# Stage 3 reads the unshifted half of its rows from their tile; one key product of the last group moves from VectorE to GpSimd; the first transfers are issued in another order

### Which function is being tuned?

```python
x = x + _L0_attn_ref(_layernorm(x), ...)   # stage 1: kv and w are cumulative sums along the sequence
x = x + _L0_ffn_ref(_layernorm(x), ...)    # two layers, stages 2 and 3 of each
x = x + _L1_attn_ref(_layernorm(x), ...)   # stage 4
x = x + _L1_ffn_ref(_layernorm(x), ...)    # stage 5

def shift_token(t):                        # in _L0_ffn_ref
    t1, t2 = jnp.split(t, 2, axis=-1)
    t2 = jnp.pad(t2, ((0, 0), (1, 0), (0, 0)))[:, :-1]
    return jnp.concatenate([t1, t2], axis=-1)

    x = x + o @ wo                         # end of stage 2
    h = shift_token(x)                     # stage 3
    mu = h.mean(-1, keepdims=True)
    var = h.var(-1, keepdims=True)
    h = (h - mu) / jnp.sqrt(var + 1e-05) * lg + lb
    h = h @ w1 + b1
    a, g = jnp.split(h, 2, axis=-1)
    h = a * jax.nn.gelu(g, approximate=False)
    x = x + h @ w2 + b2

    scores = q @ k.swapaxes(-2, -1) * scale    # stage 4: 16 heads by 16 heads for each position
    attn = jax.nn.softmax(scores, axis=-1)
    o = (attn @ v).swapaxes(1, 2).reshape(B, S, dim)
```

### What was edited?

There are three edits. In stage 3 the transfer that copied the unshifted half of the rows to `hs` is gone; statistics and normalisation read that half from `F1`, so that the normalisation is done in two operations of 128 columns where one of 256 stood. In the last group of stage 4 key product 5 is made by GpSimd as in the other groups, and no longer by VectorE. At the start TensorE waits for the first weight alone, the other two are waited for at their first use, tiles 4 to 7 of x are issued between the first four carries, and the mask after them.

```diff
-RING_D = (("q", 2, 0), ("q", 4, 0), ("q", 5, 0), ("q", 6, 0), ("q", 7, 0), ("q", 0, -1))
+RING_D = (("q", 2, 0), ("q", 4, 0), ("q", 6, 0), ("q", 7, 0), ("q", 0, -1))
-LAST_D = (0, 2, 4, 5, 6, 7)
+LAST_D = (0, 2, 4, 6, 7)
...
-            for dst, src in ((s1_wqkv, io["s1_wqkv"]), (s1_wug, io["s1_wug"]), (s1_wo, io["s1_wo"])):
+            sp.dma_start(s1_wqkv, io["s1_wqkv"]).then_inc(w1_q, 16)
+            for dst, src in ((s1_wug, io["s1_wug"]), (s1_wo, io["s1_wo"])):
                 sp.dma_start(dst, src).then_inc(w1_in, 16)
-            for t in range(1, T):
+
+            def tile_in(t):
                 sp.wait_ge(x_in, 16 * t)
                 sp.dma_start(X[:, t], xt[:, t]).then_inc(x_in, 16)
-            sp.dma_start(mask, io["mask"]).then_inc(c_rot, 16)
+
+            for t in range(1, T - B):
+                tile_in(t)
...
             def stage3(l, t):
...
-                sp.dma_start(hs[:, :, 0:P], F1[:, t, :, 0:P]).then_inc(s3_in, 16)
                 sp.dma_start(hs[1:P, :, P:D], F1[0:P - 1, t, :, P:D]).then_inc(s3_in, 16)
...
             for s in range(B):
                 carry(0, s)
+                tile_in(T - B + s)
+            sp.dma_start(mask, io["mask"]).then_inc(c_rot, 16)
             attention_weights(0)
...
-            pe.wait_ge(w1_in, 48)
+            pe.wait_ge(w1_q, 16)
...
+                    if isinstance(t, int) and y == (0, 0):
+                        pe.wait_ge(w1_in, 32)
...
+            def shifted(t, s, k):
+                return hs[:, s, P:D] if k else F1[:, t, s, 0:P]
             def norm3(l, t):
-                dve.wait_ge(s3_in, (t + l * T) * 96 + 96)
+                dve.wait_ge(s3_in, (t + l * T) * 80 + 80)
                 for s in range(B):
                     for k in range(2):
-                        i = dve.bn_stats(st3[:, s, 6 * k:6 * k + 6], hs[:, s, k * P:(k + 1) * P])
+                        i = dve.bn_stats(st3[:, s, 6 * k:6 * k + 6], shifted(t, s, k))
...
                 for s in range(B):
-                    i = dve.tensor_scalar(s3_hn[:, s], hs[:, s], mv3[:, s, 0:1], rs3[:, s, 1:2], ALU.subtract, ALU.mult)
+                    for k in range(2):
+                        i = dve.tensor_scalar(s3_hn[:, s, k * P:(k + 1) * P], shifted(t, s, k), mv3[:, s, 0:1],
+                                              rs3[:, s, 1:2], ALU.subtract, ALU.mult)
...
                 keys(n, 4)                 # VectorE's list of a group
                 max4(n, 2)
                 sub4(n, 2)
-                if n == GROUPS - 1:
-                    keys(n, 5)
...
                 products(n, 2)             # GpSimd's list of a group
-                if n < GROUPS - 1:
-                    keys(n, 5)
+                keys(n, 5)
                 products(n, 3)
```

More of the change, by code:

```diff
@@ L234, in build @@
         c_in, c_pool, c_rot, x_in, w1_in = sem("c_in"), sem("c_pool"), sem("c_rot"), sem("x_in"), sem("w1_in")
+        w1_q = sem("w1_q")
         (s1_st_ok, s1_mv_ok, s1_ve, s1_rs_ok, s1_hn_ok, s1_xh, s1_hps, s1_hT_ok, s1_qkv) = (
```

### Where does the old version spend its time?

How to read it: one execution, slowest core, us unless ns; L and a number is a source line. 1 busy time by engine, 2 the same in 40 slices (tenths; PEclk the granted TensorE clock), 3 DMA queues, 4 the chain that set the end, 5 groups by cost and what they waited for, 6 DMA issues and landing times.

```text
span 2440.7 us, 36368 instructions
## 1 busy us (share of the span) xinstructions
PE 2313.9 (95%) x10980; PEld 1466.0 (60%) x10980; DVE 1717.7 (70%) x3195; ACT 1032.4 (42%) x2703; POOL 1573.4 (64%) x1349
## 2 busy tenths in 40 slices
PE   7999899999988999899999988999999999689998
PEld 3555466666665555466666665555655555356665
DVE  4888577777753332477777763664599999978886
ACT  5665466666651111466666651111422332222332
POOL 4775787887850112588788761222599999657774
PEclk9999899999999999899999999999999999889999
DMA  4100000000002110100000001010000000000000
GB/s 156 39 0 9 13 10 9 9 10 9 2 14 78 30 30 20 51 11 10 9 9 10 2 10 47 27 30 22 1 1 1 1 1 38 1 1 18 17 17 18
DMA packets 54923, 47.95 MB, mean 20 GB/s; under 512 B 7600, under 2 KB 52288, under 8 KB 54080
## 3 DMA queue, kind: packets, MB, share of 16 engines
q1 hardware_dynamic: 54848, 47.04, 6.1%
HBM read 23.64 MB, written 6.55 MB: 12 GB/s over the span
## 4 chain that ended last, share of the span: by engine, by line
PE 37%; issue 25%; POOL 21%; DVE 12%; DMA 2%; SPq 1%; ACT 1%; POOLq 1%; DVEq 0%; ACTq 0%
PE bank L607 11%; PE bank L617 7%; POOL arena L1672 5%; POOL arena L1690 4%; POOL arena L1684 4%; PE bank L681 4%; DVE arena L1412 3%; POOL arena L1816 3%; PE bank L456 3%; PE bank L537 2%; PE bank L488 2%; PE bank L666 1%; POOL arena L1819 1%; DMA X<-in_x 1%; PE bank L708 1%
## 5 line engine op out<-in xcount | busy, mean ns | idle before, releaser
L537 PE MATMUL bank<-arena 128*128 128x512 f32 x768 | 371.1, 608 | 9.2 <-DVE arena L1226 8.3
L1672 POOL TENSOR_TENSOR arena<-arena 128x512 f32<-128x512 f32 x256 | 266.2, 1040 | 169.4 <-DVE arena L1200 169.4
L607 PE MATMUL bank<-arena 128*128 128x512 f32 (+1 forms) x704 | 317.1, 595 | 1.0 <-DVE F L1238 1.0
L898 ACT ACTIVATE arena<-arena 128x256 f32<-128x256 f32 x512 | 256.0, 502 | 71.2 <-DVE arena L1195 69.0
L961 ACT ACTIVATE arena<-bank,arena 128x512 f32<-128x512 f32 x96 | 65.9, 686 | 412.0 <-PE bank L607 412.0
L607 PEld LDWEIGHTS bank<-arena 128*128 128x128 f32 (+1 forms) x704 | 131.6, 189 | 141.1 <-issue 135.4
L1333 DVE SCALAR_TENSOR_TENSOR arena<-bank,arena 128x512 f32<-128x512 f32 x96 | 71.5, 747 | 201.3 <-ACT arena L961 201.3
L537 PEld LDWEIGHTS bank<-arena 128*128 128x128 f32 x768 | 139.4, 195 | 115.7 <-issue 110.1
L1189 DVE TENSOR_TENSOR arena<-bank,arena 128x512 f32<-128x512 f32 x256 | 174.9, 683 | 46.1 <-PE bank L507 46.1
L1773 POOL TENSOR_TENSOR arena<-arena,F 128x2048 f32<-128x2048 f32 x47 | 191.4, 4085 | 18.6 <-ACT arena L1008 9.5
L1205 DVE COPY arena<-bank 128x512 f32<-128x512 f32 x128 | 88.4, 691 | 160.7 <-PE bank L517 160.7
(11 more groups left out here) (182 smaller groups left out, 4985.9 us busy)
## 6 DMA issues: line engine op xcount, KB each, us to landing
X<-in_x SPq DMA_DIRECT2D x8, 512.0 KB, 3.8
arena<-F SPq DMA_DIRECT2D x64, 64.0 KB
arena<-F SPq DMA_DIRECT2D x16, 256.0 KB
out<-X SPq DMA_DIRECT2D x8, 512.0 KB, 2.9
arena<-F SPq DMA_DIRECT2D x64, 63.5 KB
arena<-F SPq DMA_DIRECT2D x16, 254.0 KB
arena<-in_wqkv SPq DMA_DIRECT2D x2, 1536.0 KB, 6.7
arena<-in_w SPq DMA_DIRECT2D x2, 1386.0 KB, 6.6
```

The costliest lines, as they stand in the source:

```text
L537: mm = pe.matmul(dst, s2_hT[:, k], wqkv[:, k, lo:lo + 512], start=k == 0, stop=k == KD - 1)
L607: mm = pe.matmul(bank[b + 2 * (j % 2)][0:n, :], w1[:, k, c:c + n], s3_hT[:, k], start=k == 0, stop=k == KD - 1)
L898: i = act.activation(pr[:, p, h], pr[:, p, h], ACT.Exp, bias=nmx[:, p, h:h + 1], accum_out=sm[:, p, h:h + 1])
L1672: pool.tensor_tensor(pr[:, p], pr[:, p], rsm[:, p].unsqueeze(2).broadcast_to([P, 2, 2 * P]), ALU.mult).then_inc(s2_nm, 1)
```

### How fast was the old version?

| what | before |
|---|---|
| time, median of three runs | 2444.8 us |
| the profiled execution's own time | 2442.69 us |
| its span | 2440.7 us |
| granted TensorE clock, mean | 0.981 |
| TensorE busy | 2313.9 us (95%) |
| VectorE busy | 1717.7 us (70%) |
| GpSimd busy | 1573.4 us (64%) |
| ScalarE busy | 1032.4 us (42%) |

### Did it help?

Run time stayed within half a per cent, down by 0.24%.

The changed kernel takes 2439.35 us, the median of 14 runs (2437.52 to 2440.67), beside 2445.35 us for the kernel before (14 runs, 2443.41 to 2446.43). The ratio is 0.9976, with a 95% interval of 0.9969 to 0.9984. So 6 us were gained where 22 were forecast, and the range of 2415 to 2434 us missed the time. The profiled execution of the changed kernel took 2439.1 us.

A forecast was written before the change was run, and what follows sets the result against it. Stage 3 was taken as bound by TensorE, except at tile 1 of each layer, where it waits. Terms 18 - 0.6 + 2.5 + 2 made about 22 us, giving 2423 us, between 2415 and 2434.

The forecast's parts named there:

- the order of the first transfers: Start: TensorE's 2.87 us wait for the first carry goes, with some 0.4 us of the weight wait; 2.5 us gained.
- The step that failed: Stage 3, tile 1: two large transfers of about equal size delay the rows; without the first, half of 17.8 us goes.
- the 8.4 us reckoned: Stage 3, tile 1: the shifted rows were to land near 736.5 instead of 744.94.
- The wait was priced well: Stage 3, tile 1: gain of 8.2 - 0.8 + 1.6, about 9 us in each layer.
- The statement that the normalisation needs 0.5 us more in two halves: Stage 3, tile 1: statistics, root and normalisation end 7.2 us after the landing; halving may add 0.5 us.
- The end of stage 2: End of stage 2: TensorE waits for the longer normalisation in two halves; 0.6 us lost over both layers.
- The fear that a later carry would be held: Start: tile 7 and the mask, now ahead of the weights, may hold a later carry; no separate size given.
- The last group: Stage 4, last group: the 2.28 us key product leaves VectorE, whose list sets the pace there; 2 us gained.
- GpSimd's pauses before its later products: Stage 4, last group: GpSimd idles longer before its later products than the 3.7 us the new product adds.
- The way to no gain: Shifted and small transfers set the landing, carries queue, GpSimd's product delays last sums: 2447 us; within 0.2% had chance 0.05.
- the term of 18 us: Stage 3: removing the unshifted transfer gains about 9 us in each layer, 18 in all.

### Why was the prediction wrong?

**The main cause.** The forecast was 22 us, of which 18 were to come from stage 3, and stage 3 gave nothing; the 6 us that were measured came from the order of the first transfers, which was put at 2.5. The proof for stage 3: with the edit of stage 3 alone the kernel took 2444.36 us beside 2444.44 us before. The step that failed is that the rows come late because of two large transfers of about equal size, so that without one of them the landing takes half as long. Equal size was read as equal time. The unshifted half, 128 rows, moved in about 1.4 us; the shifted half, 127 rows and 2 KB less, takes some 12 us at about 20 GB/s, and it was the one that stayed. The landing came 1.56 us earlier, not the 8.4 us reckoned. With the shifted transfer in two parts of 112 and 15 rows, and nothing else altered, the changed kernel took 2419.4 us instead of 2439.35, and the kernel before 2423.27 us instead of 2444.44, though that one still moves the unshifted half. So the shifted transfer of 127 rows held the landing, and not the amount moved. That it is the row count, and not the cut as such, is argued and not shown by a run: no run cut the rows into other parts. It is argued from the 128 rows beside it, which moved whole, and from how few engines were busy: in the last stretch of both windows views the next tile's shifted rows move at 20 GB/s at a DMA share of 0.07, and 0.07 of 16 engines is about one.

The Trainium skill, page "DMA: Bandwidth & Descriptors", section "Why a DMA increments its semaphore by 16 and not by 1", states that a copy is split over the largest number of engines up to 16 that divides the slowest dimension of both its sides, so that 127 partitions use one engine and 128 use sixteen. The traces agree: 18 to 23 GB/s at a busy share near zero for 127 rows, up to 283 GB/s for 128, and up to 250 GB/s for 112 and 15.

**What the wait is worth.** The wait was priced well: 8.2 us of standing still and 1.6 us of slow matmuls behind it, of which 0.8 us was to stay, so about 9 us in each layer. When the wait was really taken away, by cutting the shifted transfer in two in the changed kernel, 20 us went in both layers together.

**Where the 1.56 us went.** The statement that the normalisation needs 0.5 us more in two halves was near: 0.76 us, for seven short operations behind the first where there were three. The first operation is long in both kernels (2.42 us before, 2.36 after, where the others of the changed kernel took 0.33 to 0.34): it ended when GpSimd's addition beside it ended. The Trainium skill, page "SBUF — State Buffer", section "SBUF: two separate sides", says that VectorE, in some of its operations, and GpSimd share a port pair that one holds for a whole instruction while the other is blocked; this row agrees. In the first layer TensorE's wait then fell by 0.78 us, and the matmuls after it lost 0.27 and 0.51 us, at a mean granted clock of 0.55 in that stretch instead of 0.67. In the second layer the wait fell by 0.46 us and the matmuls lost 0.04.

**The end of stage 2.** It was to lose 0.6 us by the longer normalisation. It did not: from GpSimd's last long pause in the chain of stage 2, layer 0, to the start of the last addition of that stage the three kernels with the edit of stage 3 take 43.74 us and the four without it 44.49 to 44.55. The first steps of layer 1 give that back: from the first query product to GpSimd's first long pause they take 56.66 to 56.93 us with the edit and 55.06 to 55.89 without it; why stays open. Over the whole kernel the edit is zero.

**The start.** The new order of the first transfers was put at 2.5 us and measured 5.5: alone it took the kernel from 2444.44 to 2438.93 us, which is the whole of the measured gain. The term was too small because only the wait of 2.87 us was counted. The matmuls behind that wait also ran at the lower clock, 0.50 from 35.8 to 38 us: the cumulative sum took 2.05 us for 1.02. In the traces TensorE's second up-and-gate product of stage 1 starts at 34.13 instead of 38.55 us, 4.4 us earlier. The fear that a later carry would be held, now that it is issued behind tile 7, the mask and the weights, came true, at a price of about 1.3 us: that carry took 8.23 us to land in the chain, ScalarE waited 2.98 us for it, and the lead of the up-and-gate products fell from 4.7 us (54.19 for 58.91) to 3.45 us (62.14 for 65.59). In the timeline after:

```profile
59.48 0.58 ACT L886 COPY arena<-bank 32x512 f32<-32x512 f32 x1 [2.98 <-DMA arena<-arena]
...
60.21 1.10 PE L481 MATMUL bank<-arena,tri 128*128 128x512 f32 x2 [0.47 <-ACT arena L886]
```

**The last group.** The key product that GpSimd makes instead of VectorE in the last group of stage 4 was put at 2 us and gave nothing: with this edit alone the kernel took 2444.74 us beside 2444.69. That VectorE would be earlier was right, by 2.2 us at its last key product when the start of the group is taken out. That it sets the end was wrong, for the rest was taken back behind it. GpSimd's pauses before its later products were reckoned to be longer than the 3.7 us of the new one; in the trace before they were 2.87, 3.75, 4.15 and 1.69 us. TensorE stood still for 7.77 us ahead of the sums of that product, waiting for GpSimd, then 4.53 us ahead of the last sums, which took 6.54 us instead of 5.59, and the output matmuls after them took 6.77 us on the chain instead of 6.30. About 0.8 us of the 2.2 was left, below what the timed runs can tell.

**The way to no gain.** The prediction named the right one, a landing set by the shifted transfer rather than by the amount, beside the small ones, and gave no change a chance of only 0.05. The kernel came out 0.24% faster, as the 0.93 for faster by over 0.2% had it, but that was luck: the term of 18 us gave nothing, and a term of 2.5 us was worth 5.5. The row that would have told was in the trace of before: the DMA rate over the wait, a short stretch near 283 GB/s and then a plateau near 20.

### What carries over to other kernels?

Before a transfer is taken away for the time it takes, read the DMA rate over the wait: two transfers of the same size can differ eightfold in time, and a plateau at a fourteenth of the rate beside it belonged here to a transfer of 127 rows beside one of 128. Cutting 127 rows into 112 and 15 gained 20 us where removing the neighbouring transfer gained none. Price a wait of TensorE with the slow matmuls behind it, and count little on a wait that only gets a bit shorter: here the restart took back 0.78 of 0.78 us in one layer and 0.04 of 0.46 us in the other.

### What did the runs show that was not expected?

- The issue of the one-row transfers was slow only because of what stood ahead of them: 13.26 us for four behind the 127-row transfer, 2.50 us behind the same rows cut into 112 and 15. The queue's time at a line is not that line's own cost.
- A shorter wait did not mean a quicker restart: after 8.22 us of waiting the eight down matmuls took 3.51 us, after 7.44 us they took 3.78, at mean clocks of 0.67 and 0.55 in the stretch. In the second layer they took 3.78 us after 7.93 us of waiting and after 7.47. Why the first of these restarts was quicker stays open.
- The kernels with an unchanged start reached GpSimd's last long pause of layer 0's stage 2, as the chain shows it, at 682.16, 683.03, 683.36 and 684.28 us, those with the new start at 677.65, 678.64 and 679.32. So a single pair of traces can be off by 2 us: before and after differ by 3.5 us there, the means by 4.7.
